# Store waits moved from two projection blocks into the attention blocks behind them, and the last rotation pairs shared out

**Profiler page.** How to read it: one execution, slowest core, us unless ns; L and a number is a source line. 1 busy time by engine, 2 the same in 40 slices (tenths; PEclk the granted TensorE clock), 3 DMA queues, 4 the chain that set the end, 5 groups by cost and what they waited for, 6 DMA issues and landing times. The chain is left out here.

```text
span 2195.0 us, 44696 instructions
## 1 busy us (share of the span) xinstructions
PE 2037.0 (93%) x16837; PEld 1265.0 (58%) x16837; DVE 1628.8 (74%) x2894; ACT 1358.3 (62%) x2620; POOL 513.5 (23%) x574
## 2 busy tenths in 40 slices
PE   3998889999999999997999999959999999989999
PEld 3887733333333333356888888834444444448888
DVE  6776699999999999927775445877888888827433
ACT  3444348888888888853445445616777777763444
POOL 2000142121141141150013111962221212122110
PEclk9999969999999999999999999967999999999999
DMA  4002843244354355121001000884444655311000
GB/s 145 1 0 97 316 64 61 45 72 83 67 90 85 67 88 87 33 75 63 0 0 63 1 0 1 238 214 81 75 95 87 119 100 99 72 53 31 29 19 30
DMA packets 124378, 161.69 MB, mean 74 GB/s; under 512 B 54669, under 2 KB 77901, under 8 KB 124181
## 3 DMA queue, kind: packets, MB, share of 16 engines
q1 hardware_dynamic: 107108, 119.67, 25.9%
q0 software_dynamic: 16256, 37.82, 6.5%
q10 hardware_dynamic: 816, 1.57, 0.2%
HBM read 94.02 MB, written 63.70 MB: 72 GB/s over the span
## 5 line engine op out<-in xcount | busy, mean ns | idle before, releaser
L1536 ACT ACTIVATE att_probs<-att_s_exp 128x512 f32<-128x512 f32 (+3 forms) x1792 | 887.9, 552 | 226.7 <-PE att_s_exp L1435 101.3
L1568 DVE TENSOR_REDUCE att_maxes<-att_s_max 128x2 f32<-128x1024 f32 x640 | 773.6, 1223 | 75.7 <-PE att_s_max L1396 71.1
L1459 PE MATMUL att_o_ps<-att_probs,att_v_st 128*32 128x256 f32 (+1 forms) x6912 | 528.2, 377 | 19.1 <-ACT att_o_sb L1515 18.4
L1459 PEld LDWEIGHTS att_o_ps<-att_probs,att_v_st 128*32 128x32 f32 x6912 | 138.3, 108 | 269.2 <-issue 166.0
L1562 DVE CUSTOM_DVE_ANT_0 att_s_max<-att_s_max,mask_q 128x384 f32<-128x384 f32 (+3 forms) x512 | 237.2, 521 | 29.6 <-PE att_s_max L1396 26.4
L1396 PE MATMUL att_s_max<-first_k,first_q 62*128 62x512 f32 (+3 forms) x672 | 154.0, 445 | 41.9 <-DVE att_neg_max L1547 24.5
L1435 PE MATMUL att_s_exp<-first_q,first_k 64*128 64x512 f32 (+3 forms) x672 | 177.1, 480 | 2.5 <-ACT att_probs L1536 1.6
L1435 PE MATMUL att_s_exp<-w_lo,w_hi 64*128 64x512 f32 x640 | 164.7, 498 | 1.6 <-DMA w_lo<-att_m_parts 1.6
L1435 PEld LDWEIGHTS att_s_exp<-first_q,first_k 64*128 64x128 f32 x672 | 75.3, 188 | 132.9 <-ACT att_probs L1536 113.0
L1631 POOL TENSOR_TENSOR att_m_parts<-att_m_turned,att_zeros 32x128 fp32r<-32x128 f32 x64 | 28.9, 452 | 505.6 <-ACT att_m_turned L1502 372.1
L1435 PEld LDWEIGHTS att_s_exp<-w_lo,w_hi 64*128 64x128 f32 x640 | 63.2, 183 | 134.2 <-ACT att_probs L1536 123.5
(11 more groups left out here) (324 smaller groups left out, 4354.5 us busy)
## 6 DMA issues: line engine op xcount, KB each, us to landing
attention_rows<-att_o_sb POOLq DMA_DIRECT2D x64, 256.0 KB, 4.0
output_wide<-attention_weights POOLq DMA_DIRECT2D x36, 256.0 KB, 5.3
first_q<-q_parts SPq DMA_DIRECT2D x132, 64.0 KB, 5.2
first_k<-k_parts SPq DMA_DIRECT2D x66, 128.0 KB, 4.5
q_parts<-qkv_parts SPq DMA_DIRECT2D x16, 512.0 KB, 4.8
k_parts<-qkv_parts SPq DMA_DIRECT2D x16, 512.0 KB, 4.1
v_rows<-qkv_vt SPq DMA_DIRECT2D x16, 512.0 KB, 4.5
att_v_raw<-v_rows SPq DMA_DIRECT2D x32, 256.0 KB, 6.4
```

Source lines behind the costliest of these rows:

```text
L1459: mm = pe.matmul(o_ps[j * VW:(j + 1) * VW, cols], v_st[:, it.par, kt, j, :], probs[:, step % 2, j, cols], start=kt == 0 and part == 0, sto ...
L1536: act.activation(probs[:, step % 2, j, q0:512], s_exp[:, plan.bank[place], q0:512], ACT.Exp, scale=1.0 if causal else 0.25).then_inc(s["ex ...
L1568: v.tensor_reduce(maxes[:, qc, :, pairs, qt - 4 * qc, kc], banks, AX.X, ALU.max).then_inc(s["max_done"], 1)
```

**Old kernel.**

| | before |
|---|---|
| median of three executions | 2197.02 us |
| the profiled execution's own time | 2196.75 us |
| its span in the profile | 2195.0 us |
| TensorE busy | 2037.0 us (93%) |
| VectorE busy | 1628.8 us (74%) |
| ScalarE busy | 1358.3 us (62%) |
| GpSimd busy | 513.5 us (23%) |
| DMA queue 1, share of 16 engines | 25.9% |

**Computes.**

```python
x = x + 0.5 * _L0_ffn_ref(_layernorm(x), ...)
x = x + _L0_attn_ref(_layernorm(x), ...)          # softmax with key 0 half intervened on
x = x + 0.5 * _L0_ffn_ref(_layernorm(x), ...)
x = x + 0.5 * _L1_ffn_ref(_layernorm(x), ...)
...
    q = (x @ Wq.T).reshape(b, n, H, HD).transpose(0, 2, 1, 3)    # k, v alike
    q, k = _rope(q), _rope(k)
    scores = einsum('bhqd,bhkd->bhqk', q, k) * SCALE + add_mask
    out = einsum('bhqk,bhkd->bhqd', softmax(scores), v)
    x = x + out.reshape(b, n, H * HD) @ Wo.T + bo
...
x = x + 0.5 * _L1_ffn_ref(_layernorm(x), ...)
```

**Change tried.** The waits for the stores leave the two projection blocks; the attention block's sync engine and GpSimd do them first instead. Three tiles that the attention's opening writes (`maxes`, `neg_max`, `m_turned`) get storage of their own for the whole program. In `rope_stage` VectorE does the second part of pair 13 ahead of its rotation of pair 15, GpSimd keeps the second part of pair 14, and the four stores of pair 15 are issued half by the sync engine and half by ScalarE.

```diff
 QT = S // P
 KC = S // 512
 VW = 32
+UROWS = GH * 4
 
 
 def each_chunk(eng, body):
...
                              vt[:, par, :, :]).then_inc(v_out[par], 16)
 
             each_chunk_lagged(sp, body)
-            for par in range(2):
-                sp.wait_ge(parts_out[par], 16 * QK * CHUNKS // 2)
-                sp.wait_ge(v_out[par], 16 * CHUNKS // 2)
+
+        E.landing = [(parts_out[par], 16 * QK * CHUNKS // 2) for par in range(2)] + [(v_out[par], 16 * CHUNKS // 2) for par in range(2)]
 
 
 
...
 
             if n >= 2:
                 eng.wait_ge(s["p1_ready"], n - 1)
-                eng.wait_ge(s["p2_ready"], n - 1)
+                eng.wait_ge(*((s["p2_last"], 1) if n == PAIRS_IN_ALL - 1 else (s["p2_ready"], n - 1)))
             eng.wait_ge(s["multiplied"], 2 * n + 2)
             even, odd = turned_qk[:, n % 2, 0, :], turned_qk[:, n % 2, 1, :]
             eng.tensor_tensor(even, with_cos[:, n % 2, 0, :], with_sin[:, n % 2, 1, :], ALU.subtract).then_inc(done, 1)
             eng.tensor_tensor(odd, with_cos[:, n % 2, 1, :], with_sin[:, n % 2, 0, :], ALU.add).then_inc(done, 1)
+
+        def store_parts(eng, c, kind, halves):
+            for half in halves:
+                for part in range(PARTS):
+                    rows = (E.q_dram, E.k_dram)[kind][part, :, c * CHUNK:(c + 1) * CHUNK]\
+                        .rearrange("(h two i) n -> two h i n", two=KD, i=HD // KD)
+                    eng.dma_start(rows[half], parts[:, c % 2, kind * KD + half, part, :].bitcast(F32)).then_inc(parts_out[c % 2], 16)
 
         def second_parts(eng, n, done):
             c, kind = n // KINDS, n % KINDS
...
                 first_parts(KINDS * c)
                 store_v(c)
             first_parts(PAIRS_IN_ALL - 1)
+            act.wait_ge(s["p2_last"], 2)
+            store_parts(act, CHUNKS - 1, KINDS - 1, (0,))
 
         @block.gpsimd
         def _(p):
             for n in range(PAIRS_IN_ALL - 1):
                 rotate(p, n, s["rotated"])
-                if n:
+                if 0 < n < PAIRS_IN_ALL - 2:
                     second_parts(p, n - 1, s["p2_ready"])
             second_parts(p, PAIRS_IN_ALL - 2, s["p2_ready"])
 
...
             v.tensor_tensor(peak_product[:, :], peak_all[:, 0:1], peak_all[:, 1:2], ALU.mult).then_inc(s["peak_product"], 1)
             v.wait_ge(s["peak_product"], 1)
             v.tensor_scalar(E.outweighed[:, :], peak_product[:, :], (MASK - UNDERFLOW) / (2 * HD), None, ALU.is_lt)
+            second_parts(v, PAIRS_IN_ALL - 3, s["p2_last"])
             rotate(v, PAIRS_IN_ALL - 1, s["rotated_last"])
             second_parts(v, PAIRS_IN_ALL - 1, s["p2_last"])
 
...
                 put_ones(sp, E, number, E.st_sem["ones_in"])
             for c in range(CHUNKS):
                 par = c % 2
-                for kind, dram in enumerate((E.q_dram, E.k_dram)):
-                    sp.wait_ge(*((s["p2_last"], 1) if KINDS * c + kind == PAIRS_IN_ALL - 1 else (s["p2_ready"], KINDS * c + kind + 1)))
-                    for half in range(KD):
-                        for part in range(PARTS):
-                            rows = dram[part, :, c * CHUNK:(c + 1) * CHUNK].rearrange("(h two i) n -> two h i n", two=KD, i=HD // KD)
-                            sp.dma_start(rows[half], parts[:, par, kind * KD + half, part, :].bitcast(F32)).then_inc(parts_out[par], 16)
+                for kind in range(KINDS):
+                    n = KINDS * c + kind
+                    if n == PAIRS_IN_ALL - 1:
+                        sp.wait_ge(s["p2_last"], 2)
+                        store_parts(sp, c, kind, (1,))
+                        continue
+                    sp.wait_ge(*((s["p2_last"], 1) if n == PAIRS_IN_ALL - 3 else (s["p2_ready"], min(n + 1, PAIRS_IN_ALL - 2))))
+                    store_parts(sp, c, kind, range(KD))
                     if kind == 0:
                         sp.wait_ge(s["vt_ready"], c * 2 + 2)
                         sp.dma_start(E.v_dram[c * CHUNK:(c + 1) * CHUNK, :].rearrange("(t p) f -> p t f", p=P),
...
                 sp.wait_ge(E.st_sem[f"staged{number}"], 16 * STAGE_FIRST)
                 sp.wait_ge(E.st_sem[f"staged_second{number}"], 16 * STAGE_SECOND)
             sp.wait_ge(E.st_sem["ones_in"], 2 * 16 * E.early)
-            for par in range(2):
-                sp.wait_ge(parts_out[par], 16 * QK * PARTS * CHUNKS // 2)
-                sp.wait_ge(v_out[par], 16 * CHUNKS // 2)
+
+        E.landing = [(parts_out[par], 16 * QK * PARTS * CHUNKS // 2) for par in range(2)] + [(v_out[par], 16 * CHUNKS // 2) for par in range(2)]
 
 
 
...
 
 def attention_stage(nc, E, name, causal, tiles=None):
 
-    UROWS = GH * 4
     with ExitStack() as ctx:
         def sb(n, shape, dt):
             return ctx.enter_context(nc.sbuf_tensor(f"{name}_{n}", shape, dt))
...
         v_raw = sb("v_raw", [P, 2, QT, GH * HD], F32)
         v_st = sb("v_st", [P, 2, QT, GH, VW], F32)
         probs = sb("probs", [P, 2, GH, 512], F32)
-        maxes = sb("maxes", [P, KC, 2, PAIRS, 4, KC], F32)
-        neg_max = sb("neg_max", [P, KC * UROWS], F32)
-        m_turned = sb("m_turned", [KC * UROWS, P], F32)
+        maxes, neg_max, m_turned = E.maxes, E.neg_max, E.m_turned
         m_parts = sb("m_parts", [KC * UROWS, KC, MROWS, P], F32R)
         zeros = sb("zeros", [KC * UROWS, P], F32)
 
...
             with eng.Else():
                 path(general)
 
+        def stores_landed(eng):
+
+            for landed, count in E.landing:
+                eng.wait_ge(landed, count)
+
         @block.sync
         def _(sp):
+            stores_landed(sp)
             for number in range(E.early, SETS):
                 put_ones(sp, E, number, E.st_sem["ones_in"])
 
...
 
         @block.gpsimd
         def _(p):
+            stores_landed(p)
             for n, (tile, value) in enumerate(fills):
                 p.memset(tile, value).then_inc(s["constants"], 1)
                 p.wait_ge(s["constants"], n + 1)
...
         E.whole = sb("whole", [1, 1], I32)
         E.first_q, E.first_k = sb("first_q", [P, 2 * S], F32R), sb("first_k", [P, 2 * S], F32R)
         E.ones = sb("ones", [MROWS, P], F32)
+        E.maxes = sb("maxes", [P, KC, 2, PAIRS, 4, KC], F32)
+        E.neg_max = sb("neg_max", [P, KC * UROWS], F32)
+        E.m_turned = sb("m_turned", [KC * UROWS, P], F32)
         columns, row = sb("columns", [P, HID1 // P], F32), sb("row", [P, D], F32)
         w1 = [sb(f"w1_{n}", [P, KD * HID1], F32R) for n in ("hi", "lo")]
         w2 = [sb(f"w2_{n}", [P, HID1 // P * D], F32R) for n in ("hi", "lo")]
```

**Predicted.** TensorE was taken to bound the kernel nearly throughout, but to idle at both block ends. Savings of 4.1 us (layer 0) and 6.4 us (layer 1), 10.5 us, less 1.5 us, gave 2188 us, between 2178 and 2194 us 8 times in 10.

**Outcome.** The kernel needs nearly the same time, 0.31% less.

By medians the kernel went from 2192.45 us (nine executions, 2185.61 to 2201.37; the first three of them are those shown above) to 2187.91 us (nine, 2181.56 to 2192.10). The ratio to before is 0.9969, 95% interval 0.9954 to 0.9984; 0.0031 of 2192.45 us are 6.8 us, and the interval reaches from 3.5 to 10.1 us. The two medians alone lie 4.5 us apart, inside that interval.

What follows compares the result with a forecast made beforehand.

Steps and rivals of the forecast that it cites:

- The claim that both openings are paced by VectorE on operands already staged: At both block ends: VectorE's row maxima pace the attention's opening, so starting it earlier should shift all the rest.
- Layer 0's term: Layer 0's boundary: attention starts 4.7 us after the last store's issue; less 0.6 us for the engines' meeting, 4.1 us saved.
- the meeting: At both block ends: the time all engines need to meet, estimated at 0.6 us and not counted as saved.
- Layer 1's term: Layer 1's boundary: 3.2 us for the landing, 2.0 us for halved stores, 1.2 us for earlier last pairs, together 6.4 us.
- the halved stores: End of layer 1's projection: SyncE issues only two of the four stores of 4.04 us, saving 2.0 us.
- the earlier rotation: End of layer 1's projection: with one GpSimd second part moved to VectorE, the last pairs are ready 1.2 us earlier.
- The 1.5 us taken off: Taken off the 10.5 us sum: GpSimd's fills and SyncE's loads still wait for the landing, beginning hardly earlier than before.
- The time, 2188 us: Whole kernel: forecast time 2188 us, between 2178 and 2194 us 8 times in 10; within 1% of before: 0.93.
- The rival: Attention openings move, but maxima's rows come late, TensorE waits, its clock stays low longer: 2199 us; no chance of its own.

**Why the prediction came out right, and where its sum was off.**

The main cause of the measured gain is that the engines no longer meet after the landing of the projections' stores, at both boundaries. With the moved waits alone, and nothing shared out, the ratio was 0.9975 (0.9959 to 0.9990), inside the whole change's interval of 0.9954 to 0.9984; with the sharing out alone it was 1.0015 (1.0001 to 1.0029), no gain at all.

In what follows distances in layer 1 count from VectorE's last reduction of the query-key maxima in the projection, which stands ahead of everything that the change touches there. Two profiles of the same code differed by 1.2 us in such a distance.

- **The claim that both openings are paced by VectorE on operands already staged, so that an earlier start carries on.** It held in layer 0 to the last tenth: 4.27 us sooner at the attention's start, 4.35 us at the scores for the exponentials. It held less well in layer 1: 3.43 us at the start, 2.78 us at the scores.
- **Layer 0's term, 4.1 us.** It measured 4.35 us, and putting layer 1's wait back, so that layer 0's alone stayed moved, left a ratio of 0.9982, 3.9 us. The landing less the time of the engines' meeting was the right price; the meeting, estimated at 0.6 us, took 0.48 us here, from the end of the last issue to VectorE's first instruction, and 0.73 us in layer 1.
- **Layer 1's term, 6.4 us: this is the step that failed.** It was 3.2 us for the landing, 2.0 us for halving the sync engine's last four stores and 1.2 us for an earlier rotation. The first is all that came: 3.43 us with the whole change, and 3.61 us with the moved waits alone. The other 3.2 us were mis-sized; the runs show nothing of them. As to the halved stores, the sync engine ended its last issue at 13.67 us instead of 13.98 us, and with the moved waits alone, all four stores on it, at 13.49 us. Its two stores took 3.84 us, where four had taken 4.04 us, with the DMA engines 98% busy and more, so an issue had no fixed price per instruction there. That the data ahead in the queue set the price is argued from that busy share. As to the earlier rotation, VectorE's last second part ended at 8.25 us instead of 9.33 us, but the sync engine was busy issuing earlier stores until 9.78 us, and until 9.90 us before the change, so that it waited for these operands in neither. With the moved waits alone, and nothing shared out, that second part ended at 8.50 us.
- The Trainium skill's page "DMA: Bandwidth & Descriptors", section "Issuing engines are not separate DMA queues", has the transfers of all issuing engines on the same 16 DMA engines, so that issuing from several saves only the sequencer's time. The trace agrees on the engines: 291 to 325 GB/s around and behind ScalarE's issue of two of the stores, 306 to 350 GB/s in the stretches before the change, in which the sync engine issued all. The sequencer's time was hardly saved here either (3.84 us for 4.04 us).
- **The 1.5 us taken off, because GpSimd would split the first row maxima no earlier than before, so that TensorE would wait for them.** Some was lost behind layer 1's start (0.65 us), but not there: the trace after the change has no wait of TensorE for those rows. The reason given became true only when the start was brought forward by another 3.3 us: with two stores issued in the attention block TensorE waited 1.9 us for the maxima. There the scores started 4.96 us after GpSimd began the split; the 6.4 us forecast would have left about 3 us, so with that shift TensorE would have waited some 2 us, an estimate from these two numbers, near the 1.5 us taken off. The 0.65 us appears between VectorE's first instruction of the block and its first maximum, 2.00 us where it was 1.34 us, because TensorE's first score product began 1.28 us after that instruction instead of 0.61 us. What holds TensorE there isn't shown.
- **The time, 2188 us.** It was met at 2187.91 us by luck, by two errors that offset each other. The median of before was 2197.02 us in three executions and is 2192.45 us in nine, 4.6 us lower. The gain was put at 9 us; the medians differ by 4.5 us, the ratio makes it 6.8 us (3.5 to 10.1), and the two boundaries in the trace gave 4.35 + 2.78 = 7.1 us.
- **The rival, an end at 2199 us by a clock that stays low longer.** It did not come. The clock returned to its upper level 20.9 us after layer 1's scores began, and 19.3 us before the change; with the moved waits alone it was 7.1 us, with the same positions ahead of it. Over many executions that kernel was no faster than the whole change, so the clock's return is best read as scatter, though no run was made to show it.

**What to carry to other kernels.**

In a program whose blocks end for all engines together, a wait for stores at the end of a block stops every engine; moved to the first instruction that reads the data, or overwrites what a store still reads, it costs only the engines that need it, and here it gave 4.35 us and about 3 us. Before more engines are given stores to issue, look at the DMA share of that stretch: here, at 98% and more, spreading the issues moved the wait and shortened nothing. Look also at what the issuing engine does until the operands are ready: here it was still issuing earlier stores, and operands ready 1.1 us sooner gained nothing. After such a move look for the next limit: here it was the sync engine's last two issues, and with those moved into the attention as well it was GpSimd's fills ahead of the first split maxima, which still wait for the landing.

**What the runs showed of the hardware.**

- The issue time of a store was not fixed: with the DMA engines 98% busy and more, two stores of 256 KB took the sync engine 3.84 us to issue behind two that ScalarE issued, and four took it 3.96 us in another kernel at the same place.
- With part of the stores on ScalarE's queue the last landing came no earlier than with one queue. With the waits at the block ends the attention started 1.25 us later; with layer 1's wait alone put back, and the same code in layer 1, it started at the same time (17.87 for 17.83 us after the projection's last maximum). So the delay isn't steady, and its cause wasn't tested.
- Where layer 1's attention opened with the DMA engines still 95% busy or more on the stores (three kernels), TensorE's first score product began 0.94 to 1.35 us after VectorE's first instruction of the block; where the stores had landed (three kernels), 0.61 or 0.62 us. The cause wasn't tested; in two of the first three the profile shows nothing that TensorE waited for.
- VectorE's rotation next to GpSimd's subtraction took 2.66 us after the change and 2.75 us before, against 0.68 us for the like instruction behind it, which had no subtraction beside it. The Trainium skill's page "SBUF — State Buffer", section "Who interferes with whom", has a VectorE instruction with two SBUF inputs contend with a GpSimd instruction that reads SBUF; the trace agrees with these numbers, and taking one second part off GpSimd didn't remove the collision, since the other still ran.
- With TensorE busy throughout the stretches from 1480 us on until the rise, the granted clock rose from 0.50 to 1.00 (1.2 to 2.4 GHz) 7.1 us after the start of layer 1's scores in one profile and 20.9 us in another, of kernels whose scores started equally late (43.25 and 43.36 us) after the projection's last maximum.
